# Ordering the f32 and f16 sweeps of the gate and up products by the parity of the tile

### Which function is being tuned?

```python
def _L0_ffn_ref(x, w_gate, w_up, w_down):        # 512 -> 1376 -> 512, ternary weights
    xf = x / 128.0
    gate = jnp.einsum('bsh,ih->bsi', xf, w_gate)
    up = jnp.einsum('bsh,ih->bsi', xf, w_up)
    inter = jax.nn.silu(gate) * up
    inter_q = jnp.trunc(jnp.clip(inter * 128.0, -128.0, 127.0)).astype(jnp.int8)
    down = jnp.einsum('bsi,hi->bsh', inter_q.astype(jnp.float32), w_down)
    return jnp.trunc(jnp.clip(down * 128.0, -128.0, 127.0)).astype(jnp.int8)
...
x = x + 0.5 * _L0_ffn_ref(_layernorm(x), w_gate, w_up, w_down)
x = x + _L0_attn_ref(_layernorm(x))
x = x + 0.5 * _L0_ffn_ref(_layernorm(x), w_gate, w_up, w_down)
```

### Which lines change?

Before, every tile of a block other than the first runs gate hi, gate lo, up lo, up hi. After, an even tile runs gate hi, up hi, gate lo, up lo, an odd tile runs gate lo, up lo, gate hi, up hi, and the last tile (number 10) keeps its old order. In the first block nothing changes. The first tile after the attention has code of its own, in the order gate hi, up hi, gate lo, up lo, and stays as it is. The number of matmuls and the data that they take are the same.

```diff
                     sweeps = [(gate, hi), (up, hi), (gate, lo), (up, lo)]
                 elif first:
                     sweeps = [(gate, hi), (gate, lo), (up, hi), (up, lo)]
+                elif i % 2:
+                    sweeps = [(gate, lo), (up, lo), (gate, hi), (up, hi)]
+                elif i == IT - 1:
+                    sweeps = [(gate, hi), (gate, lo), (up, lo), (up, hi)]
                 else:
-                    sweeps = [(gate, hi), (gate, lo), (up, lo), (up, hi)]
+                    sweeps = [(gate, hi), (up, hi), (gate, lo), (up, lo)]
```

### What did one profiled run look like?

One profiled execution on the slowest core, in us unless ns is written; L12 is line 12 of the kernel. 1 busy time (PEld: TensorE's weight loads), 2 busy tenths in 40 slices (PEclk: granted clock), 3 DMA queues, 4 the chain that ended last, 5 costly groups with the idle time before them and its releaser, 6 DMA issues.

```text
span 489.4 us, 7674 instructions
## 1 busy us (share of the span) xinstructions
PE 472.1 (96%) x2422; PEld 296.3 (61%) x2422; DVE 309.1 (63%) x629; ACT 349.1 (71%) x640; POOL 90.5 (18%) x150
## 2 busy tenths in 40 slices
PE   7999999999999999996999899999999999999994
PEld 4666646565566565642999656656565566656551
DVE  5456658777777857669587964555555654554434
ACT  4888777888787878874466557686667676766665
POOL 4331801432152302055221101000100010000000
PEclk9999999999999999999899999999999999999998
DMA  8991421231032200000000000002000200020002
GB/s 292 356 329 61 152 80 45 64 85 41 22 83 67 59 1 0 1 1 1 1 0 1 1 2 0 1 0 87 1 2 0 86 1 0 0 87 0 0 2 90
DMA packets 22323, 25.73 MB, mean 53 GB/s; under 512 B 2448, under 2 KB 12688, under 8 KB 22288
## 3 DMA queue, kind: packets, MB, share of 16 engines
q1 hardware_dynamic: 22288, 25.30, 16.2%
HBM read 21.10 MB, written 4.19 MB: 52 GB/s over the span
## 4 chain that ended last, share of the span: by engine, by line
PE 92%; DVE 4%; ACT 2%; issue 1%; POOL 0%; ACTq 0%; POOLq 0%; DVEq 0%
PE bank L463 64%; PE bank L478 14%; PE bank L523 3%; PE bank L396 2%; PE bank L550 2%; PE bank L375 1%; PE bank L532 1%; PE bank L511 1%; DVE doubled L822 1%; DVE x_res L852 1%; PE bank L540 1%; ACT stage L707 1%; PE bank L417 1%; DVE h_st L786 0%; DVE stage L797 0%
## 5 line engine op out<-in xcount | busy, mean ns | idle before, releaser
L831 DVE SCALAR_TENSOR_TENSOR inter<-bank,up_scale,inter 128x512 f32<-128x512 f32 (+1 forms) x88 | 66.0, 750 | 100.6 <-PE bank L463 98.8
L822 DVE SCALAR_TENSOR_TENSOR doubled<-signs,inter 128x512 int16<-128x512 int8 (+1 forms) x120 | 84.8, 707 | 54.3 <-ACT signs L658 28.7
L463 PE MATMUL bank<-t_xhi,t_wup 128*128 128x512 f32 (+1 forms) x348 | 110.7, 439 | 0.0
L463 PE MATMUL bank<-t_xhi,t_wgate 128*128 128x512 f32 (+1 forms) x348 | 97.8, 402 | 0.0
L631 ACT ACTIVATE signs<-inter 128x512 int8<-128x512 f32 (+1 forms) x88 | 55.3, 629 | 52.6 <-DVE inter L831 51.9
L463 PE MATMUL bank<-t_xlo,t_hgate 128*128 128x512 f16 (+1 forms) x348 | 90.2, 382 | 0.0
L463 PE MATMUL bank<-t_xlo,t_hup 128*128 128x512 f16 (+1 forms) x348 | 89.4, 379 | 0.0
L637 ACT ACTIVATE ints<-doubled 128x512 int8<-128x512 int16 (+1 forms) x120 | 75.2, 627 | 16.9 <-DVE doubled L822 16.5
L478 PE MATMUL bank<-t_wdown,stage 128*128 128x512 bf16 (+1 forms) x352 | 77.6, 379 | 0.0
L463 PEld LDWEIGHTS bank<-t_xhi,t_wup 128*128 128x128 f32 (+1 forms) x348 | 64.9, 186 | 20.5
L624 ACT ACTIVATE inter<-bank,silu_scale 128x512 f32<-128x512 f32 (+1 forms) x88 | 60.0, 682 | 19.7 <-PE bank L463 16.8
(11 more groups left out here) (84 smaller groups left out, 455.6 us busy)
## 6 DMA issues: line engine op xcount, KB each, us to landing
stage<-in_L_ffn_w_gate_dram SPq DMA_DIRECT2D x20, 256.0 KB, 5.1
stage<-in_L_ffn_w_up_dram SPq DMA_DIRECT2D x20, 256.0 KB, 3.5
stage<-in_L_ffn_w_down_dram SPq DMA_DIRECT2D x20, 256.0 KB, 4.3
out_dram<-x_res SPq DMA_DIRECT2D x16, 256.0 KB, 2.1
x_res<-in_L_attn_x_dram SPq DMA_DIRECT2D x3, 1024.0 KB, 9.3
x_res<-in_L_attn_x_dram SPq DMA_DIRECT2D x4, 256.0 KB, 3.2
stage<-in_L_ffn_w_gate_dram SPq DMA_DIRECT2D x2, 192.0 KB, 5.1
stage<-in_L_ffn_w_up_dram SPq DMA_DIRECT2D x2, 192.0 KB, 4.9
```

The source lines that it names most:

```text
L463: last = nc.tensor.matmul(to[0:isz[i], 0, :], w[:, k, P * i:P * i + isz[i]], m.xt[part][:, k, :], start=(opens and k == 0), stop=(closes a ...
L822: nc.vector.scalar_tensor_tensor(doubled[0:n, p, :], signs[0:n, p, :], -0.5, inter[0:n, p, :], ALU.mult, ALU.add).then_inc(s.doubled, 1)
L831: nc.vector.scalar_tensor_tensor(inter[0:n, i % 2, :], bank[UP_BANK + i % 2][0:n, 0, :], up_scale[0:n, i:i + 1] if m.ternary else 2.0, int ...
```

### How long did it take before?

| what | value |
|---|---|
| time, median of 3 runs | 491.05 us (490.99 to 491.8) |
| the profiled execution's own time | 491.1 us |
| its span in the profile | 489.4 us |
| TensorE busy (PE) | 472.1 us, 96% of the span |
| weight loads (PEld) | 296.3 us, 61% |
| VectorE (DVE) busy | 309.1 us, 63% |
| ScalarE (ACT) busy | 349.1 us, 71% |
| GpSimd (POOL) busy | 90.5 us, 18% |
| chain that ended last, share of TensorE's line L463 | 64% |

### Did it help?

New time over old: 0.998, so close to no change.

| | before | after |
|---|---|---|
| median (lowest to highest) of 22 runs | 491.11 us (489.92 to 492.78) | 489.99 us (488.92 to 491.54) |
| span of the profiled execution | 489.4 us | 487.9 us |
| TensorE busy | 472.1 us | 470.3 us |
| ScalarE busy | 349.1 us | 344.3 us |

The ratio is 0.998, with a 95% interval of 0.9972 to 0.9987: the kernel is faster by 1.1 us, 0.2%.

The account below looks back on a forecast made before the run. TensorE was taken to bound the kernel where the change acts; 35 removed pairs of type changes at 0.015 us each save 0.5 us, with the later silu absorbed, giving 490.5 us, range 489.0 to 491.5 us.

Parts of the forecast that it names:

- What bounds the kernel: TensorE, 96% busy where the change acts, its matmuls following each other without a wait between tiles from the second block on.
- How many changes go: 5 of 11 type changes in each direction in each of seven blocks are removed, 35 pairs.
- Which direction costs: Within a tile, f16 to f32 is free (1.79 us); f32 to f16 takes 1.82 us, at most 0.03 us more.
- The excess that was seen in the first f16 sweep: After gate hi, the first f16 sweep takes 0.88 against 0.86 us; the cost of the change was placed there.
- The size of a pair, 0.015 us, at most 0.03: On TensorE, each removed pair of type changes was taken to save 0.015 us, at most 0.03 us.
- the f32 part: In the f32 sweeps, starts about 0.23 to 0.235 us apart were taken as slower by themselves, not a cost of changes.
- the sum of 0.5 us: Whole saving on the path that sets the end: 35 x 0.015 = 0.5 us.
- its own upper bound of 1.05 us: Largest saving on the path that sets the end: 35 x 0.03 = 1.05 us.
- The later silu is absorbed: On ScalarE, silu starts some 0.9 us later; waits of about 0.7 us a tile for the product absorb this.
- The route to 492.0 us: ScalarE, about 0.2 us late at each block's end, delays the down product: 1.4 us less 0.5 saved; slower, chance 0.11.

### Why was the prediction right on the bound and the direction, and too small on the size?

The main cause: when an f16 matmul with 128 weight columns follows an f32 matmul, its weight load is not started ahead but only with its own matmul, and TensorE loses about 30 ns (29.6 ns in a tile of the kernel before). The change removes 35 of the 69 such late loads that these sweeps have in the seven blocks behind the first. Two tiles went from 7212.5 to 7180.0 ns, and 35 x 32.5 ns = 1.14 us is the whole measured gain, from 491.11 to 489.99 us (ratio 0.998, 0.9972 to 0.9987).

What shows it: with the late load taken away by cutting the first f16 matmul of each tile to 96 columns while the order and the number of type changes stayed as before, the kernel took 489.26 us (0.9958, 0.9942 to 0.9973) and the idle time of the weight loads fell from 23.2 to 3.9 us. With the sweeps put in the new order but with as many changes as before, it took 491.15 us (0.9994, 0.9981 to 1.0007).

- **What bounds the kernel.** Right. TensorE sets the pace of the blocks: 7 x 0.17 us from the block's period, 50.91 to 50.74 us, is the gain.
- **How many changes go.** Right: 35 in each direction. The weight loads' idle times fell from 87 to 52, by 35, when the few that the profile puts down to GpSimd are counted in.
- **Which direction costs.** Right in the main: an f32 load follows an f16 load without idle time, the other way it stands idle 0.28 us. The excess that was seen in the first f16 sweep, 0.88 us against 0.86, is a first distance of 228.4 ns against 215.8 in the sweep.
- **The size of a pair, 0.015 us, at most 0.03.** This is the step that failed. It measured 32.5 ns, over twice the estimate and above its bound. The estimate took the excess from the first f16 sweep alone, and that part was right: of the 32.5 ns, 15 lie in the f16 distances. It put the f32 part at nothing, because it took every f32 distance, about 0.235 us, for a property of f32 ("the f32 sweep is slower by itself"). But the other 17 ns lie there: the sixteen f32 distances of two tiles add up to 3,734 ns before and 3,717 ns after, and to 3,702 ns with the narrow load. Starts printed to 10 ns could not tell this; a difference of 30 ns in 3.6 us had to be read from starts in nanoseconds or over many tiles. So the sum of 0.5 us should have been 1.14 us, above its own upper bound of 1.05 us.
- **The time.** 490.5 us was forecast with 489.0 to 491.5 as the range, and 489.99 us came, inside it. That it lies inside is owed to the width of the range and not to the working: the largest gain that the working allowed, 1.05 us, ends at 490.0 us, and no term led on to 489.0. A change within 0.2% was called the likeliest, at 0.61; what came is 0.23% by the medians, with an interval on both sides of the line at 0.2% but wholly below no change.
- **The later silu is absorbed.** Right. ScalarE's wait for the product fell from 51.9 to 16.0 us, its wait for the gate bank rose from 16.8 to 64.3 us, and nothing on TensorE waited for it; with the new order and the old number of changes the wait for the product is 15.7 us and the time that of before. The route to 492.0 us, a ScalarE too late at the end of each block, did not open: the last tile kept its order and the block's period fell by the whole of the five pairs.

The Trainium skill, in "TensorE: Matmul & The Clock Gate", section "Weight-path perf modes — Fast Weight Load (FWL) and DoubleRow", says that the fast load is used when there are 128 weights and the type is not FP32. The trace agrees: the 128-column f16 load took 98 ns, the 96-column one 0.12 us and the 128-column f32 load 188 ns (medians of the first and last, one row of the second).

The same page, section "Step-by-step: what each phase is for", says that TensorE pulls weight loads ahead of matmuls in flight when their row groups do not conflict or the load goes to the background weight buffer. The traces agree for the f32 loads and the 96-column f16 loads, 0.22 us ahead, and show one load that is not pulled ahead: the 128-column f16 load that follows an f32 matmul starts with its own matmul. That a quick load comes behind a slower kind of load is not enough to stop it: behind the f16 load cut to 96 columns (0.12 us), the 128-column f16 load (0.1 us) again starts 0.21 us ahead of its matmul. What it is about the f32 matmul or its weights that holds the load back no run here tells.

### What carries over to other kernels?

Where matmuls of two operand types share a loop that TensorE bounds, look in the view of waits for weight loads that stand idle "<- issue": their count says how many changes cost something, and here each was worth 16 to 30 ns. Group sweeps of one type across neighbouring tiles when banks allow it and the consumers have slack; here it gave 0.2%. Read such a price from the period of a tile or a block over many repeats, or take the suspected load away in one run, rather than from single distances at 10 ns.

### What did the runs show of the hardware that was not expected?

- A late weight load has no fixed price: 27 to 30 ns when 16 or 8 matmuls of one type stand in a row, 22 ns when 4 do, 16 ns when the types alternate one by one, though the load stands idle for 0.25 to 0.28 us each time. Over half of the price lies in the f32 distances, not beside the load (16 of 29.6 ns).
- The cost depends on the columns of the f16 load: behind f32, a load of 128 columns is late and one of 96 columns is not, and in the last case the following f16 loads of 128 columns are on time too. Cutting 32 of 128 weight columns from one matmul in 16, which leaves their part of the product out, took 1.9 us off the kernel.
- The f32 matmuls with 512 columns stand 232 ns apart on average when 16 follow each other (228 to 238 ns, in a pattern that repeats every six), the f16 ones 215.8 ns, although the f32 weight load of 188 ns starts a matmul ahead. Why was not tried.
